# Eight-piece layer norms made one operation each, halves of the recurrence moved to GpSimd, and two loops reordered, in a two-layer network on eight cores

## The edit

Layer norms work on all 8 chunks in one operation, with the per-column statistics and the per-row weights broadcast; scale and bias become two operations. In emit_eigenstate the imaginary halves go to GpSimd; the real and imaginary scans are two. emit_l3's mixes are three operations each, mixv's on GpSimd. emit_l1b and emit_l4 issue `pipe(t)` ahead of `pre(t + 1)`. In emit_l1a the coupling matmuls take float32 and a cast goes away.

```diff
 def stats(self, x_chunks, n, nch=NCHUNK, comp=False, first=None, x_all=None):
+        if x_all is not None:
+            b.op("scalar", lambda e: e.activation(
+                self.xb[:, 0:nch, :n], x_all, AF.Copy, bias=0.0, scale=1.0), extra=first)
...
-            for c in range(nch):
-                last = e.activation(self.xb[:, c, :n], self.xb[:, c, :n], AF.Square, bias=0.0, scale=1.0)
+        b.op("scalar", lambda e: e.activation(
+            self.xb[:, 0:nch, :n], self.xb[:, 0:nch, :n], AF.Square, bias=0.0, scale=1.0),
...
 def emit_eigenstate (three such groups)
-    b.op("vector", lambda e: e.tensor_mul(r3(ta[:, 0:n]), r3(bt[:, 0:n]), b16h(W17i)))
-    b.op("vector", lambda e: e.tensor_add(y[:, n:2 * n], y[:, n:2 * n], ta[:, 0:n]))
+    b.op("gpsimd", lambda e: e.tensor_mul(r3(y[:, n:2 * n]), r3(bt[:, n:2 * n]), b16h(W17r)))
+    b.op("gpsimd", lambda e: e.tensor_mul(r3(tc[:, 0:n]), r3(bt[:, 0:n]), b16h(W17i)))
+    b.op("gpsimd", lambda e: e.tensor_add(y[:, n:2 * n], y[:, n:2 * n], tc[:, 0:n]))
...
 def emit_l1a, pre (emit_l1b, emit_l2a, emit_l3, emit_l4 likewise)
+        b.op("vector", lambda e, x=x, yy=yy: e.tensor_sub(yy[:, :, :], x[:, :, :], mB),
+             extra=({"sdma": stm[t - 3]} if t - 3 in stm else None))
+        b.op("vector", lambda e, yy=yy, xb=xb: e.tensor_mul(xb[:, :, :], yy[:, :, :], A2B))
+        b.op("vector", lambda e, xb=xb: e.tensor_mul(xb[:, :, :], xb[:, :, :], gB))
+        b.op("vector", lambda e, xb=xb: e.tensor_add(xb[:, :, :], xb[:, :, :], bB))
+        b.op("gpsimd", lambda e, yy=yy: e.tensor_mul(yy[:, :, :], yy[:, :, :], AB))
...
 def emit_l1b (post as in emit_l2b, emit_l3, emit_l4)
-            ("vector", lambda e, i, a=a, x1=x1: e.tensor_add(a[:, i, :], a[:, i, :], x1[:, i, :])),
+            ("gpsimd", lambda e, i, a=a, x1=x1: e.tensor_add(a[:, i, :], a[:, i, :], x1[:, i, :])),
...
+        b.op("vector", lambda e, a=a: e.tensor_sub(a[:, :, :], a[:, :, :], mB))
+        b.op("vector", lambda e, a=a: e.tensor_mul(a[:, :, :], a[:, :, :], AB))
+        b.op("vector", lambda e, a=a, xs=xs: e.tensor_add(a[:, :, :], a[:, :, :], xs[:, :, :]))
...
     for t in range(NT):
+        pipe(t, mmax(preSnap[t], pipeEnd.get(t - 1),
+                     {"sdma": stm[t - 2]} if t - 2 in stm else None))
+        pipeEnd[t] = b.now()
         if t + 1 < NT:
-            b.scope_push()
+            b.scope_push(base=preSnap[t])
             pre(t + 1)
             b.scope_pop()
             preSnap[t + 1] = b.now()
-        pipe(t, mmax(preSnap[t], pipeEnd.get(t - 1),
-                     {"sdma": stm[t - 2]} if t - 2 in stm else None))
-        pipeEnd[t] = b.now()
         loadx1(t + 2)
...
 def emit_l3
+        for mix, tm, om, meng in ((mixk, tmk, omk, "vector"), (mixv, tmv, omv, "gpsimd"),
+                                  (mixr, tmr, omr, "vector")):
...
+            sc = rf if meng == "vector" else ssb
+            b.op(meng, lambda e, sc=sc, tmB=tmB: e.tensor_mul(sc[:, :, :], xn[:, :, 1:TT + 1], tmB))
+            b.op(meng, lambda e, mix=mix, omB=omB: e.tensor_mul(mix[:, :, :], xn[:, :, 0:TT], omB))
+            b.op(meng, lambda e, mix=mix, sc=sc: e.tensor_add(mix[:, :, :], mix[:, :, :], sc[:, :, :]))
...
 def emit_l4
+            b.scope_push(base=mmax(preSnap[t], postEnd.get(t - 2)))
             pre(t + 1)
```

More of the change, by code:

```diff
@@ L291, in mkcomp, with stats @@
             self.A2 = self.b.sbuf("ln_A2", [128, self.nn], F32)
-    def stats(self, x_chunks, n, nch=NCHUNK, comp=False, first=None):
+    def stats(self, x_chunks, n, nch=NCHUNK, comp=False, first=None, x_all=None):
         b, cst = self.b, self.cst
@@ L296, in stats, with copies @@
             self.mkcomp(n)
-        def copies(e):
-            last = None
-            for c in range(nch):
-                last = e.activation(self.xb[:, c, :n], x_chunks(c), AF.Copy, bias=0.0, scale=1.0)
-            return last
-        b.op("scalar", copies, extra=first)
+        if x_all is not None:
+            b.op("scalar", lambda e: e.activation(
+                self.xb[:, 0:nch, :n], x_all, AF.Copy, bias=0.0, scale=1.0), extra=first)
+        else:
+            def copies(e):
+                last = None
+                for c in range(nch):
+                    last = e.activation(self.xb[:, c, :n], x_chunks(c), AF.Copy, bias=0.0, scale=1.0)
+                return last
+            b.op("scalar", copies, extra=first)
         b.mm(self.psS[:, :n], [(cst["ones"][:, :], self.xb[:, c, :n]) for c in range(nch)])
         psS_mark = b.val["tensor"]
-        def squares(e):
-            last = None
-            for c in range(nch):
-                last = e.activation(self.xb[:, c, :n], self.xb[:, c, :n], AF.Square, bias=0.0, scale=1.0)
-            return last
-        b.op("scalar", squares, after={"scalar": b.val["scalar"], "tensor": psS_mark})
+        b.op("scalar", lambda e: e.activation(
+            self.xb[:, 0:nch, :n], self.xb[:, 0:nch, :n], AF.Square, bias=0.0, scale=1.0),
+            after={"scalar": b.val["scalar"], "tensor": psS_mark})
         b.mm(self.psQ[:, :n], [(cst["ones"][:, :], self.xb[:, c, :n]) for c in range(nch)])
@@ L404, in r3 @@
         return ap.rearrange("p (g f) -> p g f", f=16)
-    b.op("vector", lambda e: e.tensor_mul(r3(y[:, 0:2 * n]), r3(bt[:, 0:2 * n]), b16(W17r)))
+    tc, td = scratch["tc"], scratch["td"]
+    b.op("vector", lambda e: e.tensor_mul(r3(y[:, 0:n]), r3(bt[:, 0:n]), b16h(W17r)))
     b.op("vector", lambda e: e.tensor_mul(r3(ta[:, 0:n]), r3(bt[:, n:2 * n]), b16h(W17i)))
     b.op("vector", lambda e: e.tensor_sub(y[:, 0:n], y[:, 0:n], ta[:, 0:n]))
-    b.op("vector", lambda e: e.tensor_mul(r3(ta[:, 0:n]), r3(bt[:, 0:n]), b16h(W17i)))
-    b.op("vector", lambda e: e.tensor_add(y[:, n:2 * n], y[:, n:2 * n], ta[:, 0:n]))
+    b.op("gpsimd", lambda e: e.tensor_mul(r3(y[:, n:2 * n]), r3(bt[:, n:2 * n]), b16h(W17r)))
+    b.op("gpsimd", lambda e: e.tensor_mul(r3(tc[:, 0:n]), r3(bt[:, 0:n]), b16h(W17i)))
+    b.op("gpsimd", lambda e: e.tensor_add(y[:, n:2 * n], y[:, n:2 * n], tc[:, 0:n]))
     b.op("vector", lambda e: e.tensor_tensor_scan(
[L412 to L415, removed]
+        p[:, 0:n], eg["mask"][:, 0:n], y[:, n - 1::-1], 0.0, ALU.mult, ALU.add))
+    b.op("vector", lambda e: e.tensor_tensor_scan(
+        p[:, n:2 * n], eg["mask"][:, 0:n], y[:, 2 * n - 1:n - 1:-1], 0.0, ALU.mult, ALU.add))
+    sufr = p[:, n - 1::-1]
+    sufi = p[:, 2 * n - 1:n - 1:-1]
+    b.op("vector", lambda e: e.tensor_mul(r3(z[:, 0:n]), r3(sufr), b16h(U16r)))
     b.op("vector", lambda e: e.tensor_mul(r3(ta[:, 0:n]), r3(sufi), b16h(U16i)))
     b.op("vector", lambda e: e.tensor_sub(z[:, 0:n], z[:, 0:n], ta[:, 0:n]))
-    b.op("vector", lambda e: e.tensor_mul(r3(ta[:, 0:n]), r3(sufr), b16h(U16i)))
-    b.op("vector", lambda e: e.tensor_add(z[:, n:2 * n], z[:, n:2 * n], ta[:, 0:n]))
+    b.op("gpsimd", lambda e: e.tensor_mul(r3(z[:, n:2 * n]), r3(sufi), b16h(U16r)))
+    b.op("gpsimd", lambda e: e.tensor_mul(r3(tc[:, 0:n]), r3(sufr), b16h(U16i)))
+    b.op("gpsimd", lambda e: e.tensor_add(z[:, n:2 * n], z[:, n:2 * n], tc[:, 0:n]))
     a16r = W17r[:, 16:17]
@@ L450, in emit_eigenstate @@
     b.op("vector", lambda e: e.tensor_add(cout[:, 0:n], z[:, 0:n], ta[:, 0:n]))
[L451 to L454, removed]
+    b.op("gpsimd", lambda e: e.tensor_mul(r3(tc[:, 0:n]), b16h(W17r, True), GiB))
+    b.op("gpsimd", lambda e: e.tensor_mul(r3(td[:, 0:n]), b16h(W17i, True), GrB))
+    b.op("gpsimd", lambda e: e.tensor_add(tc[:, 0:n], tc[:, 0:n], td[:, 0:n]))
+    b.op("gpsimd", lambda e: e.tensor_add(cout[:, n:2 * n], z[:, n:2 * n], tc[:, 0:n]))
     if carry_ap is not None:
         b.op("vector", lambda e: e.tensor_add(cout[:, 0:1], cout[:, 0:1], carry_ap[:, 0:1]))
-        b.op("vector", lambda e: e.tensor_add(cout[:, n:n + 1], cout[:, n:n + 1], carry_ap[:, 1:2]))
+        b.op("gpsimd", lambda e: e.tensor_add(cout[:, n:n + 1], cout[:, n:n + 1], carry_ap[:, 1:2]))
     if nch > 1:
@@ L461, in emit_eigenstate @@
             bt[:, CH - 1::CH][:, 0:nch - 1]))
-        b.op("vector", lambda e: e.tensor_add(
+        b.op("gpsimd", lambda e: e.tensor_add(
             cout[:, n + CH::CH][:, 0:nch - 1], cout[:, n + CH::CH][:, 0:nch - 1],
@@ L467, in mk_eig_scratch @@
 def mk_eig_scratch(b, n):
+    y = b.sbuf("eg_y", [64, 2 * n], F32)
     return {
-        "y": b.sbuf("eg_y", [64, 2 * n], F32),
+        "y": y,
         "p": b.sbuf("eg_p", [64, 2 * n], F32),
-        "z": b.sbuf("eg_z", [64, 2 * n], F32),
+        "z": y,
         "G": b.sbuf("eg_G", [64, 2 * (n // SEG)], F32),
@@ L474, in mk_eig_scratch @@
         "tb": b.sbuf("eg_tb", [64, n], F32),
+        "tc": b.sbuf("eg_tc", [64, n], F32),
+        "td": b.sbuf("eg_td", [64, n], F32),
     }
@@ L498, in emit_l1a @@
     flag = load_cols(b, "flag_s", d["flag"], 1)
-    wcp = b.sbuf("wcp", [64, 64], BF16)
+    wcp = b.sbuf("wcp", [64, 64], F32)
     b.op("gpsimd", lambda e: e.memset(wcp[:, :], 0.0),
@@ L516, in emit_l1a @@
     ct = b.sbuf("ct", [64, 2 * TT], F32)
```

(97 more changed lines are left out.)

## What the kernel has to compute

```python
x = x + LN(L0_attn(LN(x)))  # eigenstate recurrence, gate, then MLP
x = x + LN(L0_ffn(LN(x)))   # (silu(x wg) * (x wu)) wd, dequantised weights
x = x + LN(L1_attn(LN(x)))  # RWKV-like: shift mixes, k*v scan, sigmoid gate
x = x + LN(L1_ffn(LN(x)))   # low rank: U1, V1, gelu, U2, V2
```

## The kernel as it stood

| | |
|---|---|
| time, median of 3 runs | 10658.83 us (10610.24 to 10761.31) |
| the profiled execution, its time | 10606.6 us |
| its span | 10604.9 us |
| busy: PE, DVE, ACT, POOL | 39%, 26%, 18%, 3% |
| chain that ended last: PE, DVE, issue, DMA, ACT, POOL | 37%, 21%, 14%, 11%, 10%, 2% |
| ACT layer-norm piece of 512 columns, of 256 | 616 ns, 403 ns |

### Its profile

How to read it: one execution, slowest core, us unless ns; L and a number is a source line. 1 busy time by engine, 2 the same in 40 slices (tenths; PEclk the granted TensorE clock), 3 DMA queues, 4 the chain that set the end, 5 groups by cost and what they waited for, 6 DMA issues and landing times.

```text
span 10604.9 us, 84045 instructions; the slowest of 8 cores (10554.5 to 10604.9 us)
## 1 busy us (share of the span) xinstructions
PE 4130.0 (39%) x20418; PEld 2044.3 (19%) x20418; DVE 2782.0 (26%) x4476; ACT 1908.7 (18%) x3529; POOL 297.4 (3%) x292
## 2 busy tenths in 40 slices
PE   0212221555555553466663444133333333324433
PEld 0000000444444442222321111011111111101110
DVE  2232220222222221222220111233433343422222
ACT  0111110222222221111110111111111111124332
POOL 0112120000000000000000000000000000000000
PEclk9555555777777776778886667566666666667766
DMA  1000004000000002110103111200000000010000
GB/s 34 0 25 24 32 16 103 17 25 25 25 25 25 25 25 49 51 39 21 40 32 99 60 56 56 64 16 16 2 15 16 16 16 16 8 52 16 32 32 24
DMA packets 198225, 336.30 MB, mean 32 GB/s; under 512 B 3408, under 2 KB 114288, under 8 KB 195568
## 3 DMA queue, kind: packets, MB, share of 16 engines
q1 hardware_dynamic: 110992, 158.34, 4.5%
q10 hardware_dynamic: 82912, 120.59, 3.2%
q0 software_dynamic: 3840, 52.00, 2.9%
HBM read 262.24 MB, written 120.59 MB: 36 GB/s over the span
## 4 chain that ended last, share of the span: by engine, by line
PE 37%; DVE 21%; issue 14%; DMA 11%; ACT 10%; DVEq 3%; POOL 2%; another core or an unknown queue 1%; ACTq 0%; POOLq 0%; SPq 0%
PE ps1a L210 9%; PE ps1b L210 9%; ACT ln_xb L310 3%; ACT ln_xb L301 3%; DVEq L152 3%; PE ln_psQ L165 3%; PE ln_psS L165 3%; DVE ln_A L326 2%; PE ps2b L210 2%; PE ps2a L210 2%; DMA xt<-s_t 2%; PE ps41a L210 1%; PE psKa L210 1%; PE psKb L210 1%; PE psRa L210 1%
## 5 line engine op out<-in xcount | busy, mean ns | idle before, releaser
L165 PE MATMUL ln_psS<-ln_xb,c_ones 128*128 128x512 bf16 (+1 forms) x776 | 282.4, 544 | 2715.3 <-ACT ln_xb L301 2715.3
L315 DVE TENSOR_SCALAR ln_m<-ln_psS 128x512 f32<-128x512 f32 (+1 forms) x97 | 57.5, 593 | 3633.0 <-PE ln_psQ L165 3633.0
L165 PEld LDWEIGHTS ln_psS<-ln_xb,c_ones 128*128 128x128 bf16 x776 | 100.1, 138 | 2881.4 <-issue 2867.7
L165 PE MATMUL ln_psQ<-ln_xb,c_ones 128*128 128x512 bf16 (+1 forms) x776 | 283.2, 545 | 414.1 <-ACT ln_xb L310 414.1
L210 PE MATMUL psKa<-mixk,wk_s 128*128 128x512 bf16 x288 | 86.0, 450 | 846.0 <-DVE mixr L956 846.0
L310 ACT ACTIVATE ln_xb<-ln_xb 128x512 bf16<-128x512 bf16 (+1 forms) x776 | 352.8, 537 | 343.7 <-PE ln_psS L165 343.7
L210 PE MATMUL ps1a<-ht,wd_s 128*128 128x512 bf16 x864 | 206.8, 399 | 472.4 <-DMA xt<-s_t 373.8
L210 PE MATMUL ps1a<-xn2b,w_s 128*128 128x256 bf16 x2304 | 330.1, 291 | 77.9 <-ACT h1b L675 44.0
L210 PE MATMUL ps1a<-y2b,wg_s 128*128 128x512 bf16 x864 | 217.5, 397 | 345.7 <-DMA hq_t<-ht 318.0
L210 PE MATMUL ps1b<-xn2b,w_s 128*128 128x256 bf16 x2304 | 317.8, 284 | 2.7
L326 DVE RECIPROCAL ln_A<-ln_t 128x512 f32<-128x512 f32 (+1 forms) x97 | 267.6, 2759 | 191.3 <-ACT ln_t L324 179.1
(11 more groups left out here) (275 smaller groups left out, 7119.1 us busy)
## 6 DMA issues: line engine op xcount, KB each, us to landing
xt<-s_t SPq DMA_DIRECT2D x35, 2048.0 KB, 8.9
hq_t<-ht ACTq DMA_DIRECT2D x9, 3072.0 KB, 11.1
ht<-hq_t SPq DMA_DIRECT2D x9, 3072.0 KB, 12.1
xt<-xs SPq DMA_DIRECT2D x9, 2048.0 KB, 8.8
x_t<-y ACTq DMA_DIRECT2D x9, 2048.0 KB, 7.2
x1t<-x_t SPq DMA_DIRECT2D x18, 1024.0 KB, 5.3
xst<-xs SPq DMA_DIRECT2D x18, 1024.0 KB, 5.4
s_t<-ao ACTq DMA_DIRECT2D x18, 1024.0 KB, 4.8
```

The source lines that it names most:

```text
L165: last = e.matmul(ps_ap, l, r, start=(i == 0), stop=(i == n - 1))
L315: b.op("vector", lambda e: e.tensor_scalar(self.m[:, :n], self.psS[:, :n], inv, None, ALU.mult))
```

## Expected

No engine is full: a serial chain, where VectorE durations and hand-overs between two tiles' matmuls count in full. Stage terms sum to -335 us from runs near 10,640, predicting 10,310 us, range 10,150 to 10,500.

## Timing with the edit

Change in run time: -5.2%.

The changed kernel takes 10077.9 us (median of 10 runs, 10064.24 to 10231.25) against 10755.84 us of the kernel before on the same chips: a ratio of 0.9476, 95% interval 0.9415 to 0.9536. The profiled executions span 10604.9 and 10068.6 us. In some executions the cores of one half of the chip take over 1% longer: medians and ranges are of all runs, ratios of the runs without this, spans and stage lengths of a core outside the slower half.

The account below looks back on a forecast made before the run.

Parts of the forecast that it names:

- The FFN's two halves: FFN up and down stages: joined norms save VectorE and ScalarE time, -91 and -132 us over nine tiles.
- The MLP term: MLP stage: moved norm exposes 17 us, but closing norm, statistics, square root and load wait save more: about -65 us.
- The RWKV term: RWKV stage: closing norm -10, first norm -5, statistics -3, mixes +13 with one on GpSimd: -47 us.
- The eigenstate term: Eigenstate stage: joined norm -8 us, eigenstate halves on GpSimd in the same serial chain +8: about 0.
- The low-rank term: Low-rank FFN: norm moved behind the matmuls, 18 us exposed against 18 saved: 0.
- The rival: GpSimd at half rate on broadcast or bf16 operands: 540 us more, 10,850 us; chance of over 2% slower 0.04.

## Looking back

### Why the prediction was right in its mechanism and short in its size

The prediction was 10,310 us, from a sum of -335 us, with a range of 10,150 to 10,500; the kernel took 10077.9 us, with a ratio to the one before of 0.9476 (0.9415 to 0.9536), and the traced span fell by 536 us. Of the 201 us between sum and span, 102 lie in the MLP stage, 77 in the RWKV stage and 24 in the eigenstate stage.

- **The main cause is as forecast.** The kernel is a serial chain of short dependent operations, and joining eight pieces into one takes out the waits between them. With the joined operations (and the float32 coupling) alone, the old issue order and no move to GpSimd, the kernel took 9749.09 us (ratio 0.912, 0.8975 to 0.9264), its span 973 us below that of the kernel before. With the VectorE pieces cut apart again, but issued without waits between them, the changed kernel's span grew by only 140 us: most of the gain is the waiting and the hand-over of 0.31 to 0.46 us in front of each piece, not VectorE's start-up for each instruction. ScalarE's pieces were issued without waits already; joined, a pass takes 3.61 us in place of 4.27 (512 columns) or 1.91 in place of 2.56 (256). Two passes for each of 97 norms make at most some 130 us by this estimate; they were not cut apart by themselves.
- **Where nothing but joining happened the sum was right.** A joined VectorE operation was put at 4.43 us by the slope from 256 to 512 columns, and measures 4.43. The FFN's two halves, forecast at 8.7 and 13.2 us of VectorE and 1.5 us of ScalarE less a tile, so -91 and -132 us, lost 91 and 135.
- **The MLP term, -65 us, was the first step to fail.** It had the next tile's norm exposed behind the matmuls, 17 us, against 13 saved in the closing norm, 2.6 in the statistics, 2 at the square root and 5 by not waiting for the xs load; these parts sum to -5.6 us a tile and -101 over 18 tiles, so the sum was wrong by 36 us. The stage lost 167. Over eleven tiles in its middle a tile went from 130.1 us to 121.7, -8.4. In a tile read in both traces the exposed norm costs 17.0 us, as forecast (its stretch on the chain grew from 10.1 to 27.1); the closing norm saves 15.0, statistics included (38.0 to 23.0); the xs load is off the path, 5.5; and the matmul stretch is 4 us shorter (about 65 to 61), where 2 were forecast. Of these 4 us, waits for ScalarE in front of the first half's matmuls are 2.1 us a tile (44.0 - 7.1 us of idle time, over 18), the 2 that were forecast, and the mean of these matmuls fell from 291 and 284 ns to 285 and 280, 1.3 us a tile, which was not forecast; why they got shorter is not shown. From the start of the last tile's matmuls to the end of the stage it lost 34 us (234.0 to 199.8), because two closing norms follow each other there with no exposed norm between them.
- **The RWKV term, -47 us, was mis-sized by GpSimd.** GpSimd's operation over 4,096 columns was put at 9.5 us from the 1.26 over 512 in float32. In float32 it took 8.80, and the three of the mix that moved there, which write bf16, 7.01, 7.02 and 7.91: 7.3 us a tile less than forecast, 65 us over nine tiles, of the 77 by which the stage beat its term.
- **The eigenstate term, 0, was 24 us short.** It set 8 us a tile saved in the joined norm against 8 lost by halves of the recurrence on GpSimd. With those halves back on VectorE the stage took 58 us less, so they cost 6.4 us a tile; without them it is 82 us shorter than before, 9.1 a tile, for the joined norm and the float32 coupling together.
- **The low-rank term, 0, was right (+5 us), and hid two large numbers.** It set 18 us a tile for the exposed norm against 18 saved by joining. With the joined operations alone the stage lost 128 us; with only the old order put back into the changed kernel it lost 133 and the MLP stage 139, and the kernel took 9901.24 us (ratio 0.928, 0.9138 to 0.9422).
- **The rival, GpSimd at half its rate on broadcast or bf16 operands, did not come true:** without broadcast GpSimd took 0.72 us for 256 columns and 1.26 for 512, so 8.8 for 4,096 by this slope, and the float32 operation with a broadcast took 8.80; those that write bf16 were faster. But the moves to GpSimd did cost what serial durations say: with them back on VectorE the kernel took 9979.18 us (ratio 0.9325, 0.927 to 0.938), its span 183 us shorter. Of this the eigenstate stage gave 58 us and the RWKV stage 118, where VectorE had stood still for 22.8 us a tile while GpSimd did the mix that costs 14.5 on VectorE.

### What to carry to other kernels

Where every operation waits for the one before, count operations and waits on the chain, not busy time: one wide operation in place of eight dependent ones, or eight issued under one wait, takes out most of the hand-overs. Work handed to another engine only helps if the first engine has something else to do meanwhile; in a serial chain the slower engine's duration counts in full. Before a norm is moved behind the matmuls, look at what it ran beside: here it had been hidden under them, and moving it cost more than the load wait that it removed.

### What the runs showed of the hardware

- GpSimd's two-input operation over 4,096 columns took 8.80 us in float32, 7.01 where two float32 inputs gave a bf16 output, and 7.91 with bf16 inputs and output. In the operations of 7.01 one input is also held constant along each row of 512 columns, so what the type does in them is not shown: in float32 throughout, 64x512 operations with one input held constant over 16 columns at a time (and the other repeated every 16) took 1.07 us, the rest 1.25 to 1.26. The Trainium skill, "GPSIMD Engine Reference", section 3.1, gives 4,497 ns for 2,048 float32 columns on GpSimd and 2,293 on VectorE; the traces agree (8.80 us for twice the columns; 2.29 us for 2,048 on VectorE). The Trainium skill, same page and section, calls about 2.6 cycles an element the floor for two inputs; the 7.01 us here lie a fifth below the float32 time.
- VectorE pieces of 256 columns last 425 ns alone, but start 0.34 us apart when nothing is waited for (2.77 us for eight): each starts 0.08 us before the one ahead of it has ended.
- The hand-over between two VectorE operations goes by the number of wait instructions in front of the second; `b.op` puts one there for each semaphore. In the trace of the kernel before, the gap was 0.10 us (median) with one wait, 0.31 with five, 0.38 with six and 0.45 with seven, so some 0.07 us more for each wait from five on. The same pair of operations shows it in the changed kernel, first with five waits, then, inside `b.pipe`, with one, where the scan starts 0.10 us after kv ends:

```profile
6814.15 0.69 DVE L991 TENSOR_TENSOR kv<-kf,psVa 128x512 f32<-128x512 f32 x1 [9.26 <-PE psVa L210]
6815.15 1.28 DVE L992 TENSOR_TENSOR_SCAN ssq<-dec,scol,kv 128x512 f32<-128x512 f32 x1 [0.31 <-DVE kv L991]
...
6827.50 0.69 DVE L991 TENSOR_TENSOR kv<-kf,psVb 128x512 f32<-128x512 f32 x1 [10.60 <-PE psVb L210]
6828.29 1.28 DVE L992 TENSOR_TENSOR_SCAN ssq<-dec,scol,kv 128x512 f32<-128x512 f32 x1
```

So most of the hand-over is waits for semaphores other than the one that the operation depends on. Eight pieces with one wait each would take 8 x (0.425 + 0.10) = 4.2 us by this estimate, in place of 7.1; a kernel without the other waits was not run.
